# VectorE's last v ahead of the attention statistics, small roots behind ScalarE's last head root, and no copy of y1

## The diff under test

On VectorE `head_v(i + 1, 3)` moves ahead of `stats_a` and `sum_squares` at the end of the loop's body. On ScalarE the root of the norms and the roots of the two variances move from behind head 1's roots to behind head 3's root, with the feed-forward network's variance first. GpSimd's copy of y1 into `x_res` is gone, together with its semaphore; `stats_b` reads `Y1` itself.

```diff
@@ ScalarE, body
                     if has(0):
                         head_root(i, j)
-                    if j == 1 and has(7):
+                    if j == 3 and has(-7):
+                        variance_root(i - 7, *NORM_B)
+                    if j == 3 and has(-6):
+                        variance_root(i - 6, *NORM_A)
+                    if j == 3 and has(7):
                         norm_root(i + 7)
-                    if j == 1 and has(-6):
-                        variance_root(i - 6, *NORM_A)
-                    if j == 1 and has(-7):
-                        variance_root(i - 7, *NORM_B)
                     if has(1) and j < 3:
                         keep_recip_q(i + 1, j)
@@ GpSimd
-            def keep_y1(k):
-                need(pool, "y1_ready", k + 1, alone=True)
-                nc.gpsimd.tensor_copy(XR[:, k, :], Y1[:]).then_inc(S["y1_copied"], 1)
...
                 if has(-6):
-                    keep_y1(i - 6)
-                if has(-6):
                     hidden(i - 6)
@@ VectorE
             def stats(k, src, dst, st, ps_sem, y_sem, bn, mv):
                 need(dve, ps_sem, k + 1)
-                nc.vector.tensor_tensor(dst[:], PB, XR[:, k, :], ALU.add).then_inc(S[y_sem], 1)
+                nc.vector.tensor_tensor(dst[:], PB, src, ALU.add).then_inc(S[y_sem], 1)
...
-                need(dve, "y1_copied", k)
                 nc.vector.tensor_scalar(Y1[:], YA[:], STA[:, 6:7], STA[:, 10:11], ALU.subtract,
                                         ALU.mult).then_inc(S["y1_ready"], 1)
...
             def stats_b(k):
-                dve.wait_ge(S["y1_copied"], k + 1)
-                stats(k, None, YB, STB, "down_ps", "yb_done", "bnb_done", "mvb_ready")
+                dve.wait_ge(S["y1_ready"], k + 1)
+                stats(k, Y1[:], YB, STB, "down_ps", "yb_done", "bnb_done", "mvb_ready")
 
             def stats_a(k):
                 dve.wait_ge(S["qkvb_ev"], k + 1)
-                stats(k, None, YA, STA, "wo_ps", "ya_done", "bna_done", "mva_ready")
+                stats(k, XR[:, k, :], YA, STA, "wo_ps", "ya_done", "bna_done", "mva_ready")
@@ VectorE, body
                 if has(-5):
                     copy_attention_turned(i - 5)
+                if has(1):
+                    head_v(i + 1, 3)
                 if has(-5):
                     stats_a(i - 5)
                 if has(8):
                     sum_squares(i + 8)
-                if has(1):
-                    head_v(i + 1, 3)
```

More of the change, by code:

```diff
@@ L231, in emit @@
             turned_0 turned_1 recip_q_ps recip_q_ev score_ps r_done u_done v_done roots_done added_0 added_1 added_2 added_3 ln_done e_done pv_done first_root vg_ready ot_ev o_ps o_ev
-            rz_done on_ready ont_ps ont_ev wo_ps ya_done bna_done mva_ready rsta rsta_ready y1_ready y1_copied y1t_ps y1t_ev
+            rz_done on_ready ont_ps ont_ev wo_ps ya_done bna_done mva_ready rsta rsta_ready y1_ready y1t_ps y1t_ev
             up_ps up_ev gate_ps silu_done gate_tanh passed h_ready down_ps yb_done bnb_done mvb_ready rstb rstb_ready x1_ready stored setup_small
```

## What the kernel has to compute

```python
q, k, v = (project(shape(x @ W.T + b)) for W, b in ...)      # project: x * tanh(n) / (n + EPS), n the norm of a head's row
q = q * sigmoid(radial_weights)
dist2 = q_norm2 + k_norm2_t - 2.0 * qk
denom = max((1 - q_norm2) * (1 - k_norm2_t), EPS)
scores = -arccosh(max(1 + 2 * dist2 / denom, 1 + EPS)) / sqrt_c / sqrt(8)
out = softmax(scores) @ v
y1 = layernorm(x + out @ Wo.T + bo + x @ Wb.T + bb)
x1 = layernorm(y1 + (silu(y1 @ wg.T) * (y1 @ wu.T)) @ wd.T)
```

## The kernel as it stood

| | before |
|---|---|
| time, median of 3 runs (lowest to highest) | 1783.67 us (1782.86 to 1784.68) |
| profiled execution, its own time | 1781.04 us |
| its span in the trace | 1779.2 us |
| VectorE (DVE) busy | 1408.4 us (79%) |
| ScalarE (ACT) busy | 1218.5 us (68%) |
| TensorE (PE) busy | 1135.2 us (64%) |
| GpSimd (POOL) busy | 615.9 us (35%) |

### Profiler output for the unedited kernel

One profiled execution on the slowest core, in us unless ns is written; L12 is line 12 of the kernel. 1 busy time (PEld: TensorE's weight loads), 2 busy tenths in 40 slices (PEclk: granted clock), 3 DMA queues, 4 the chain that ended last, 5 costly groups with the idle time before them and its releaser, 6 DMA issues. The chain is left out here.

```text
span 1779.2 us, 19280 instructions
## 1 busy us (share of the span) xinstructions
PE 1135.2 (64%) x3756; PEld 483.7 (27%) x3756; DVE 1408.4 (79%) x2719; ACT 1218.5 (68%) x1049; POOL 615.9 (35%) x985
## 2 busy tenths in 40 slices
PE   2244655765666665666666657555604988988897
PEld 0001111222222222222222222222403454453534
DVE  5798888999899989999899988873485877869721
ACT  3469999998899888989898999996202323333231
POOL 4423323343333434344343411110164543624400
PEclk9997665666557566666556666767756998999999
DMA  1067867866676567756677578675000000000000
GB/s 36 16 123 155 158 117 149 153 123 130 134 143 131 111 126 152 143 113 118 134 143 142 113 145 161 119 142 126 0 0 1 1 0 12 0 1 12 0 12 12
DMA packets 101779, 160.54 MB, mean 90 GB/s; under 512 B 73440, under 2 KB 83936, under 8 KB 85344
## 3 DMA queue, kind: packets, MB, share of 16 engines
q0 software_dynamic: 18432, 134.23, 37.9%
q1 hardware_dynamic: 83296, 25.73, 7.5%
HBM read 6.84 MB, written 2.10 MB: 5 GB/s over the span
## 5 line engine op out<-in xcount | busy, mean ns | idle before, releaser
L1324 DVE SCALAR_TENSOR_TENSOR u<-scores,u 128x1024 f32<-128x1024 f32 x256 | 301.5, 1219 | 19.0 <-PE scores L421 9.7
L421 PE MATMUL scores<-op_qk 64*128 64x512 bf16 x512 | 206.4, 525 | 110.0 <-DVE u L1324 108.3
L1307 DVE TENSOR_SCALAR u<-recip_q_bc,recip_k 128x512 f32<-128x512 f32 x512 | 246.0, 542 | 24.5 <-DMA v<-u 15.4
L772 ACT ACTIVATE w<-v 128x2048 f32<-128x2048 f32 x128 | 234.0, 1898 | 23.0 <-PE bc_pv L433 22.6
L778 ACT ACTIVATE w<-w,curvature_sb 128x2048 f32<-128x2048 f32 x128 | 245.8, 1991 | 0.4
L1039 POOL DMA_DIRECT2D v<-u x128 | 115.1, 900 | 332.0 <-ACT u L754 227.5
L433 PE MATMUL bc_pv<-w,v_group 128*9 128x512 f32 x1024 | 217.6, 693 | 11.7 <-DVE recip_q_bc L1296 7.2
L648 PE MATMUL scores<-u,qk_rows 128*128 128x512 f32 x512 | 221.9, 595 | 0.4 <-DVE u L1627 0.4
L410 PE MATMUL bc_pv<-op_qk,sel_inv 64*128 64x512 bf16 x128 | 76.2, 595 | 114.7 <-ACT recip_q_bc L766 95.7
L1333 DVE SCALAR_TENSOR_TENSOR v<-u 128x2048 f32<-128x2048 f32 x64 | 148.3, 2318 | 0.3
L1057 POOL TENSOR_TENSOR silu_gate<-silu_gate,up 128x384 f32<-128x384 f32 x28 | 34.3, 1226 | 303.0 <-DVE silu_gate L1391 303.0
(11 more groups left out here) (264 smaller groups left out, 2228.3 us busy)
## 6 DMA issues: line engine op xcount, KB each, us to landing
v<-u POOLq DMA_DIRECT2D x128, 1024.0 KB, 8.6
x_in<-in_x SPq DMA_DIRECT2D x32, 64.0 KB, 1.7
op_qk<-qk_rows SPq DMA_TRANSPOSE x128, 2.5
qk_rows<-in_h SPq DMA_DIRECT2D x2, 1024.0 KB
out_x<-x_res SPq DMA_DIRECT2D x8, 256.0 KB, 2.2
qk_rows<-in_w SPq DMA_DIRECT2D x3, 256.0 KB
w_qkvb_sb<-in_w_qkvb SPq DMA_DIRECT2D x1, 256.0 KB, 2.3
qk_rows<-in_pos_emb SPq DMA_DIRECT2D x16, 0.3 KB
```

The lines of the kernel that those rows point to most:

```text
L421: ins = nc.tensor.matmul(SC[half][:, c, :], OP[64 * e:64 * e + 64, p, 1, kt * P:(kt + 1) * P], OP[64 * e:64 * e + 64, p, 0, :], start=True ...
L772: nc.scalar.activation(W[:, j, :], V[:, j, :], ACT.Ln, bias=0.0 if j in TWO_ROOTS else 1.0, scale=1.0 if j in TWO_ROOTS else 2.0).then_inc ...
L1307: ins = nc.vector.tensor_scalar(U[:, j, kt * SEQ:(kt + 1) * SEQ], RAS[:, j, :], RB[:, (b % 3) * QT + kt, ds(g * 4 + j, 1)], 1.0 / EPS, ALU ...
L1324: nc.vector.scalar_tensor_tensor(u, SC[half][:].rearrange("p a b -> p (a b)"), 0.0, u, ALU.max, ALU.mult).then_inc(S["u_done"], 1)
```

## Timing with the edit

Run time stayed within half a per cent, down by 0.31%.

| | before | after |
|---|---|---|
| time, median of 14 runs (lowest to highest) | 1784.31 us (1780.05 to 1787.09) | 1778.24 us (1776.53 to 1780.33) |
| profiled execution, its own time | 1781.04 us | 1779.35 us |
| its span in the trace | 1779.2 us | 1777.4 us |
| VectorE busy | 1408.4 us | 1396.4 us |
| ScalarE busy | 1218.5 us | 1218.5 us |

The ratio is 0.9969 with a 95% interval of 0.9961 to 0.9977: the kernel became about 5.5 us faster, inside the range given, and less than half of the 13 us forecast.

A forecast was written before the change was run, and what follows sets the result against it. The prediction took VectorE, almost without a gap in layer 0's loop, as the bound. A gain of 0.5 us times 26, 13 us, with nothing from the copy's removal, gave 1770.5 us, range 1757 to 1784.

The forecast's parts named there:

- its one regular wait: Layer 0's loop, attention's statistics: VectorE waits 1.06 us for TensorE's output projection, 26 times, 27.1 us; head 3's v covers it.
- ScalarE's late root: Variance's root behind head 3's, ending between 634.2 and 634.8 us; VectorE waits for it, keeping 0.2 to 0.8 us.
- The gain per iteration: Layer 0's loop: 0.5 us kept of VectorE's 1.06 us wait, taken 26 times, 13 us in all.
- The strongest way to the other side: ScalarE's logarithms: half a microsecond lost in 12 iterations, about 1790 us; chance of slower by over 0.2%: 0.13.
- the slack of the early root: At the layer norm's reciprocal: gone where roots start so late that the variance's root comes after 635.0 us.
- The copy's removal: GpSimd's copy of y1, said to be off the path; removing it gives nothing by itself.

## Afterwards

### Why the prediction was right in the wait it named and wrong in the sum

- **VectorE bounds the full loop, and its one regular wait, 1.06 us for TensorE's output projection, is covered by head 3's v.** Right. After the change the statistics follow v at once; with v put back alone the wait returned and the kernel took 1787.72 us, 0.33% more than before.
- **The wait changes into one for ScalarE's late root, and 0.2 to 0.8 us per iteration, 0.5 as the likeliest, is gained.** Right in kind, and at the low end in size: 1.06 us of waiting went and 0.79 us came, so the exchange gives 0.27 us. The period of the full loop fell by more, from 36.63 to 36.02 us, and that these 0.61 us lie near the 0.5 is partly luck, since the rest comes from the length of rows, which the forecast did not count. 0.41 us came from the row that writes x1 (0.67 us before, 0.26 after, start to start), on which GpSimd's square of the scaled rows no longer falls, and 0.22 us from the u and v rows, half of it from the u rows, which became as much shorter with the copy taken out alone; 0.29 us was lost in small gaps and rows.
- **The gain per iteration is taken 26 times, as often as the wait stood in the list.** This is the step that failed. Only 16 of the 26 periods are of the full loop, and they gave 9.7 us. In the late iterations, where no new tiles are prepared and ScalarE sets the pace, the period did not fall but rose, from 32.70 to 34.13 us; by ScalarE's own rows eight periods took 259.01 us in place of 251.53, so 7.5 us were lost. The cause of the late loss is the place of the variance roots: behind head 3's root they hold VectorE's layer norms for 3.3 to 4.9 us, these hold TensorE, and ScalarE's logarithms wait for it, 15.3 us in all in place of 7.8. With the roots put back early alone the eight periods took 250.37 us. With v late, where the full loop does not depend on the roots (36.54 us with late ones, 36.49 with early), late roots made the kernel slower than before (1.0033, 1.0020 to 1.0046) and early ones did not (0.9984, 0.9974 to 0.9993).
- **The strongest way to the other side: the slack of the early root is gone, and a late root costs half a microsecond in the 12 iterations in which ScalarE's logarithms had waited for TensorE.** That way exists, but mainly in the late iterations and at another price: 0.9 us in each of the eight late periods on average. The list of before also has 7 more such waits, 15.8 us, on the row ahead of the logarithms, which the 12 left out. The late roots took away more than half of the full loop's gain.
- **The copy's removal gives nothing by itself.** Wrong by a little: with the copy taken out alone the ratio was 0.9984 (0.9974 to 0.9993), some 2.8 us. Off the path of the waits, it lengthened VectorE's u rows by 0.11 us per iteration.

So the main cause of the measured 5.5 us is the exchange of waits and rows in the full loop, 0.61 us for 16 periods, less the 7.5 us that the late roots cost where ScalarE is the bound. By the rows ahead of ScalarE's exponentials the trace after is 1.0 us late at iteration 8, gains 9.9 us in the 16 periods, loses 7.5 us in the next eight, and is 1.4 us ahead at iteration 32. Some 4 us of the difference in the medians lie between executions, and no trace places them. The time lost up to iteration 8 was not followed further: the reciprocal there waits 1.76 us for its late root and starts 2.0 us later than before, and with the roots put back early alone it starts 0.8 us later.

With the roots put back early alone the kernel took 1775.38 us, and with the new order in the full loop alone 1774.16 us, against 1778.24 us of the whole change. The first of these ratios, 0.9960 (0.9946 to 0.9974), is within noise of the whole change's 0.9969 (0.9961 to 0.9977), and the second, 0.9947 (0.9930 to 0.9964), is at the edge of it. What the late roots cost is shown by the traces, and in time by the two kernels with v late.

What holds the full loop at 36.0 us differs by the order. With early roots VectorE has no wait for a root left, and the square on GpSimd holds the period: with that cut to one column it was 35.15 us. The same cut under late roots left 36.03 us, so there it is something else; the waits, VectorE's 0.79 us for the root and ScalarE's 0.48 us for the broadcast, point to a round trip: VectorE from the layer norm to the copy of the turned attention, TensorE's projection and broadcast, ScalarE's copy, two heads and the root. That the root closes this trip is shown, since with the roots back early the wait is gone; the other legs are read from the trace alone.

### What to carry to other kernels

Before a gain per iteration is multiplied, count the iterations by stage: in a pipeline that fills and drains, another engine bounds the ends, and a small operation that is moved behind a long one on that engine may be harmless in the middle and costly there. Where a small result releases another engine's whole chain, keep it early on the engine that bounds the stage, or give each stage its own order. And when a wait vanishes but the period stays, look at the durations: the time may have gone into longer rows, which no list of waits shows.

### What the runs showed of the hardware that was not expected

VectorE's and GpSimd's instructions lengthen each other. In the kernel after with its roots put back early, four u rows of one head took 1.67 us alone, and those of another 2.59 us with GpSimd's 0.88 us square beside them: the rows grew by 0.92 us, about the whole of the square. In the other direction, GpSimd's square of y, which took 0.81 us before, takes 2.57 us after, when it begins under head 3's v of 2.28 us:

```profile
626.49 2.57 POOL L991 TENSOR_TENSOR y_sq<-y_qkv 128x384 f32 x1 [1.12 <-DVE x_res L1219]
```

VectorE's v began at 626.09 us and ended at 628.37, the square began at 626.49, and it ended 0.69 us after v. The Trainium skill's page "SBUF — State Buffer", section "Who interferes with whom", says that the two engines share a pair of ports, that a VectorE instruction with two inputs in SBUF, or one in a two-port mode such as tensor_scalar can enter, contends for it with a GpSimd instruction that reads SBUF, and that the second one blocks until the first is done instead of sharing. Both numbers agree with that: one instruction's length is added to the other's.
